# Decoder layer with a mixture of experts: epsilon added on GpSimd, two casts and one split moved in GpSimd's queue

## The diff under test

GpSimd adds epsilon to the variances of the seven pairs of blocks, in place of VectorE, which keeps it for the last two blocks. GpSimd casts the inputs of token blocks 2 and 3 directly behind their splits. It splits the hidden values of shared block 2 only once the second half of the routing weights exists.

```diff
--- before.py
+++ after.py
@@ -1267,8 +1267,14 @@
                 nc.gpsimd.tensor_tensor(hid_parts[:, 1, t], hid_s[:, t % 2], hid_parts[:, 0, t], ALU.subtract).then_inc(sem("hid_lo"), 1)
 
             def finish(i):
-                r = rstd3[:, finals[i][0]:finals[i][-1] + 1]
-                pool.wait_ge(sem("ln3_var"), i + 1)
+                rows_ = slice(finals[i][0], finals[i][-1] + 1)
+                r = rstd3[:, rows_]
+                if len(finals[i]) > 1:
+                    pool.wait_ge(sem("ln3_aggr"), finals[i][-1] + 1)
+                    nc.gpsimd.tensor_scalar(r, mean_var3[:, rows_, 1], EPS, None, ALU.add).then_inc(sem("ln3_var"), 1)
+                    pool.wait_ge(sem("ln3_var"), i + 1)
+                else:
+                    pool.wait_ge(sem("last3_var"), i - len(finals) + 3)
                 nc.gpsimd.tensor_tensor(r, r, expo[:, 0:len(finals[i])], ALU.pow).then_inc(sem("ln3_rstd"), 1)
                 if len(finals[i]) > 1:
                     pool.wait_ge(sem("ln3_rstd"), i + 1)
@@ -1300,12 +1306,13 @@
             inverse_root(3)
             normalise_block(3)
             split_x(2)
+            cast_x(2)
             split_x(3)
-            cast_x(2)
+            cast_x(3)
             finish(0)
             finish(1)
+            pool.wait_ge(sem("weight"), 2)
             split_hidden(2)
-            cast_x(3)
             finish(2)
             finish(3)
             split_hidden(3)
@@ -1571,9 +1578,11 @@
                 dve.wait_ge(sem("ln3_stats"), finals[i][-1] + 1)
                 for b in finals[i]:
                     nc.vector.bn_aggr(mean_var3[:, b], stats3[:, b % 2]).then_inc(sem("ln3_aggr"), 1)
+                if len(finals[i]) > 1:
+                    return
                 dve.wait_ge(sem("ln3_aggr"), finals[i][-1] + 1)
                 r = slice(finals[i][0], finals[i][-1] + 1)
-                nc.vector.tensor_scalar(rstd3[:, r], mean_var3[:, r, 1], EPS, None, ALU.add).then_inc(sem("ln3_var"), 1)
+                nc.vector.tensor_scalar(rstd3[:, r], mean_var3[:, r, 1], EPS, None, ALU.add).then_inc(sem("last3_var"), 1)
 
             def final_rows(i):
                 dve.wait_ge(sem("ln3_rstd"), i + 1)
```

## The computation

```python
def _layernorm(x, axis=-1, eps=1e-05):
    m = jnp.mean(x, axis=axis, keepdims=True)
    v = jnp.var(x, axis=axis, keepdims=True)
    return (x - m) / jnp.sqrt(v + eps)
...
scores = jax.nn.sigmoid((xt @ gate.T).astype(jnp.float32))
_, sel = jax.lax.top_k(scores + expert_bias[None, :], TOP_K)
top_scores = jnp.take_along_axis(scores, sel, axis=1) * ROUTE_SCALE
...
for e in range(NUM_EXPERTS):
    h = jax.nn.silu(xb @ w1e.T) * (xb @ w3e.T)
    oe = (h @ w2e.T).astype(routed.dtype)
    out_r = out_r + jnp.where((expert_ids == e)[:, None], oe, 0.0)
hs = jax.nn.silu(xt @ shared_w1.T) * (xt @ shared_w3.T)
out = hs @ shared_w2.T
out = out.at[token_idx].add(out_r)
...
x = _layernorm(x + _L0_ffn_ref(x, ...), axis=-1)
```

## Where the time went without the edit

| what | us |
|---|---|
| time, median of 3 runs | 743.87 (742.12 to 744.98) |
| the profiled execution's own time | 742.52 |
| its span | 740.7 |
| TensorE busy | 717.5 (97%) |
| VectorE busy | 574.1 (78%) |
| ScalarE busy | 442.1 (60%) |
| GpSimd busy | 379.2 (51%) |
| silu of one expert's columns, ScalarE L1391, mean | 0.375 |
| copy of a turned unit, ScalarE L1397, mean | 0.607 |
| power of the variances, GpSimd L1272, x9, mean | 0.695 |
| addition of epsilon, VectorE L1576, x9, median | 0.169 |

### Its profile

One profiled execution on the slowest core, in us unless ns is written; L12 is line 12 of the kernel. 1 busy time (PEld: TensorE's weight loads), 2 busy tenths in 40 slices (PEclk: granted clock), 3 DMA queues, 4 the chain that ended last, 5 costly groups with the idle time before them and its releaser, 6 DMA issues. The chain is left out here.

```text
span 740.7 us, 17060 instructions
## 1 busy us (share of the span) xinstructions
PE 717.5 (97%) x5874; PEld 396.3 (54%) x5874; DVE 574.1 (78%) x1104; ACT 442.1 (60%) x870; POOL 379.2 (51%) x420
## 2 busy tenths in 40 slices
PE   8899999999999999999999999999989999999897
PEld 3455555555656555565656555565553333335464
DVE  5677768686776868677676868879888999897877
ACT  7834546754444575454458455455458777778686
POOL 2868427483342748333364965555430331377754
PEclk9999999999999999999999999999999999999999
DMA  6695331214642122353212323533004300000001
GB/s 207 187 225 173 85 58 57 57 57 91 174 89 57 57 57 57 88 168 98 52 61 57 87 85 56 108 67 74 1 3 143 104 24 24 23 1 2 29 31 57
DMA packets 34298, 57.91 MB, mean 78 GB/s; under 512 B 7056, under 2 KB 11920, under 8 KB 33680
## 3 DMA queue, kind: packets, MB, share of 16 engines
q1 hardware_dynamic: 33680, 57.08, 30.3%
q10 hardware_dynamic: 576, 0.31, 0.1%
HBM read 54.10 MB, written 2.36 MB: 76 GB/s over the span
## 5 line engine op out<-in xcount | busy, mean ns | idle before, releaser
L303 POOL TENSOR_TENSOR cum_rows<-cum_rows,cum_t 128x512 f32<-128x512 f32 x128 | 136.3, 1075 | 195.3 <-DMA cum_rows<-cum_scratch 195.3
L833 PE MATMUL pring<-xt_hi,w_hi 128*128 (+1 forms) x576 | 171.7, 380 | 0.0
L833 PE MATMUL pring<-xt_lo,w_hi 128*128 (+1 forms) x576 | 171.4, 379 | 0.0
L833 PE MATMUL pring<-xt_hi,w_lo 128*128 (+1 forms) x576 | 171.4, 379 | 0.0
L675 DVE TENSOR_TENSOR bt<-pring,bt 128x512 f16<-128x512 f32 x128 | 88.0, 687 | 69.8 <-ACT bt L460 69.6
L460 ACT CAST bt<-pring 128x512 f16<-128x512 f32 x128 | 74.5, 582 | 112.9 <-PE pring L833 112.5
L679 DVE TENSOR_TENSOR ct<-pring,ct 128x512 f16<-128x512 f32 x128 | 88.1, 688 | 52.6 <-ACT ct L464 52.3
L875 PEld LDWEIGHTS pscore<-ct,bt 128*128 128x128 f16 x1536 | 95.8, 98 | 34.7 <-issue 6.4
L875 PE MATMUL pscore<-ct,bt 128*128 128x128 f16 x1536 | 106.7, 219 | 3.4 <-issue 2.1
L464 ACT CAST ct<-pring 128x512 f16<-128x512 f32 x128 | 74.7, 584 | 52.9 <-PE pring L833 52.9
L833 PEld LDWEIGHTS pring<-xt_lo,w_hi 128*128 128x128 f16 x576 | 56.3, 98 | 68.0
(11 more groups left out here) (172 smaller groups left out, 961.7 us busy)
## 6 DMA issues: line engine op xcount, KB each, us to landing
cum_rows<-cum_scratch SPq DMA_DIRECT2D x32, 1024.0 KB, 8.0
w_raw<-in_w_in SPq DMA_DIRECT2D x35, 256.0 KB, 6.5
q_rows<-in_xt SPq DMA_DIRECT2D x4, 512.0 KB, 11.0
acc<-in_x SPq DMA_DIRECT2D x1, 2048.0 KB, 8.4
vals<-in_vals SPq DMA_DIRECT2D x16, 128.0 KB, 2.1
out<-acc SPq DMA_DIRECT2D x7, 256.0 KB, 2.2
w_raw_e<-in_w_up SPq DMA_DIRECT2D x1, 1024.0 KB, 6.9
w_raw_e<-in_w_gate SPq DMA_DIRECT2D x1, 1024.0 KB, 5.0
```

The lines of the kernel that those rows point to most:

```text
L303: nc.gpsimd.tensor_tensor(rows[:, par, :, q], rows[:, par, :, q], own, ALU.subtract).then_inc(sem("since"), 1)
L833: mm = nc.tensor.matmul(bank[name][:], w[:, c, k, cols], x[:, k, bass.ds(n % TB, 1), :].rearrange("p o n -> p (o n)"), start=(i == 0), sto ...
```

## Measured

Change in run time: -0.44%.

The kernel with the change takes 738.54 us (median of 16 runs, 737.58 to 743.74), the kernel before 742.5 us in 16 runs of its own (741.23 to 746.25). The ratio is 0.9956 with a 95% interval of 0.9941 to 0.997: faster by 0.44%, or 0.0044 x 742.5 = 3.3 us, with 2.2 to 4.4 us as the interval; the two medians are 3.96 us apart, within it.

A forecast was written before the change was run, and what follows sets the result against it. VectorE was taken to set the time between units 12 and 16. Of 1.7 us freed there ScalarE might keep 0.2 us, and additions net of the tail gave 0 to 0.1 us: 743.87 - 1.6 = 742.3 us, range 740.6 to 743.8 us.

The forecast's parts named there:

- The routing chain: VectorE's routing, units 12 to 16: ending two holds by GpSimd's split and cast frees 1.7 us; ScalarE may keep 0.2 us.
- The first epsilon: First pair's epsilon on VectorE, 678.42 us: ending its 1.62 us hold gives next to nothing, the chain running through ScalarE's silu.
- The other additions: Epsilon additions elsewhere on VectorE: some 0.17 us each, mostly off the chain; 0 to 0.1 us gained net of the tail.
- The tail: Kernel end: GpSimd's added instruction of about 0.3 us just uses up the 0.35 us idle before its last power.
- The way to a slower kernel: GpSimd's delayed last normalisation holds the routing instruction at 695.35 us, ScalarE bounds the rest, tail grows 0.5 us: 744.4 us.
- The base: Time of the kernel before the change from which the forecast subtracted its gain: 743.87 us.

The follow-up runs named there:

- Epsilon alone: Kernel before the change, with only the pairs' epsilon moved to GpSimd and its queue otherwise as before: 740.34 us against 742.38 us, ratio 0.9969.
- the moves alone: Kernel before the change, with GpSimd's new order of casts and split, epsilon left on VectorE: 741.46 us against 742.38 us, ratio 0.9979.

## Afterwards

### Why the prediction was partly right

The forecast was 742.3 us, from 743.87 - 1.6 us, with 740.6 to 743.8 us as the range; measured were 738.54 us, below that range, against 742.5 us. A gain was forecast and came, at twice its size: 3.3 us (2.2 to 4.4) by the clocked runs. In the traces the expert stage is 3.54 us shorter, counted from VectorE's aggregation of the last attention statistics to its last normalisation. The main cause is that GpSimd's casts and subtractions of 512 and 1024 columns no longer hold small VectorE instructions on the path. There were three such holds: one of 1.62 us on the first pair's epsilon, whose end gave 1.23 us, and two of about 1 us in the routing chain, whose end gave 1.63 us. The unit numbers below are those of VectorE's multiplications.

- **The routing chain: right.** The forecast took two held instructions, 1.19 and 0.95 us against 0.22 us free, as 1.7 us on the path. Between units 12 and 13 the kernel gained 1.63 us, and both instructions now take 0.23 us. It expected ScalarE to keep 0.2 us; VectorE still leads there, and at most 0.07 us was kept. The place of the split is what counts: with the whole change but without the wait that puts the split behind the weights, its two halves held the two instructions for 0.49 and 1.21 us, and the stage was 1.21 us longer than with it (one execution).
- **The first epsilon: the step that failed.** The forecast saw the hold of 1.62 us and valued it at next to nothing, because "the chain there goes through ScalarE's silu at 679.86 us". It was worth 1.23 us. With nothing changed but this addition's place in VectorE's queue, two units later, it took 0.16 us and the stage became 1.23 us shorter. With the epsilon moved to GpSimd and nothing else changed, unit 12 came 1.24 us sooner. In the kernel before, TensorE stood 1.14 us waiting for unit 7's products, which VectorE started only behind the held addition. The silu named in the chain was unit 8's; unit 7's four were done at 678.92 us, 1.04 us before VectorE began unit 7. Both units' silus increment one semaphore, and the chain view had put VectorE's wait down to a later increment than the one that unit 7 needs.
- **The other additions: under-sized.** Forecast was 0.17 us each, mostly off the path, and 0 to 0.1 us in the sum together with the tail. From unit 13 to unit 16 the gain was 0.41 us, of which 0.25 us is there only when the epsilon moves: with only GpSimd's order changed, that stretch took 6.90 us against 7.06 us before and 6.65 us with the whole change. The last 0.16 us is the routing's last product. It took 0.38 us where one of GpSimd's normalisations had begun 0.33 us ahead of it, and 0.23 us in every kernel where none had begun. Up to unit 31 another 0.18 us came, and 0.09 us behind it. With only GpSimd's order changed, neither did: those stretches took 28.62 and 4.97 us, against 28.59 and 4.97 us before and 28.41 and 4.88 us with the whole change.
- **The tail: right.** The forecast let GpSimd's new addition on the last pair, put at 0.3 us without a row to show it, use up the 0.35 us that its last power had free. It takes 0.24 us, and the chain after runs on GpSimd from it to the last power, with no wait for VectorE in between. The tail didn't become longer: from unit 31 to the last normalisation it takes 4.88 us, against 4.97 us before. Its end, by the chain of waits after (POOLq is the part of GpSimd that starts its instructions):

```profile
732.32 0.24 POOL rstd L1274
...
735.89 0.54 POOL rstd L1278
736.43 0.60 POOLq L1047
...
737.06 0.41 DVE acc L1590
```

- **The way to a slower kernel: it didn't happen.** GpSimd's second normalisation was to take the split's place as what holds the routing. It ended at 696.40 us, 0.15 us before the first of the two routing instructions began, and the tail didn't grow.
- **The parts don't add up.** Epsilon alone shortens the stage by 2.34 us and the moves alone by 1.75 us, in sum 4.09 us against 3.54 us for both. The difference is the routing stretch: without the first hold VectorE reaches the routing earlier against GpSimd's queue and loses less there (3.05 us from unit 12 to 13, against 3.48 us before and 1.85 us after).
- **The base: off by 1.4 us.** The forecast started from 743.87 us, the median of three runs; 16 runs gave 742.5 us. That would have put the figure 1.4 us too high with a right gain as well. Of 29 further runs of the kernel before, the 19 with a granted clock of 0.999 or 1.0 have a median of 742.02 us and the 10 with a lower one 744.6 us, so three runs say little of a change of this size.

The Trainium skill, page "SBUF — State Buffer", section "Who interferes with whom", says that a VectorE instruction with two SBUF inputs contends with a GpSimd instruction that reads SBUF, that one in a two-port mode, which `tensor_scalar` can enter, contends with GpSimd too, and that whoever issues first gets the shared pair of ports for the whole instruction. The traces agree for GpSimd's casts and subtractions: the held instructions end 0.02 to 0.1 us behind the GpSimd instruction, while the multiplication of unit 7, with one of its two tensors in PSUM, and the aggregation, with one input, ran beside the split of input block 2 in 1.09 (four instructions) and 0.24 us. They don't agree for GpSimd's normalisation and its power: VectorE instructions with two SBUF inputs took their free 0.23 us beside these, so there the measurement decides.

### What to carry to other kernels

Look for instructions that take several times as long as their twins of the same shape, and see which engine's instruction ends where they end: the cure may be to move either of the two in its queue. Value such a hold by what the next engine downstream did meanwhile (here TensorE's idle 1.14 us), and check a releaser that the chain names against that engine's own timeline when several units count on one semaphore. When an effect is a few tenths of a per cent, count from an instruction that both traces share, as the stages before it shift by more than the effect.

### What the runs showed of the hardware that was not expected

Not every GpSimd instruction on SBUF holds VectorE for its whole length. After the change VectorE's routing runs beside GpSimd's normalisation of two blocks and its power of the variances. GpSimd's timeline after, then VectorE's:

```profile
690.41 2.43 POOL L1282 TENSOR_SCALAR acc<-acc,mean_var,rstd 128x256 f32<-128x256 f32 x2
692.81 0.23 POOL L1274 TENSOR_SCALAR rstd<-mean_var 128x2 f32<-128x2 f32 x1
693.12 0.73 POOL L1278 TENSOR_TENSOR rstd<-rstd,expo 128x2 f32<-128x2 f32 x1
```

```profile
692.41 0.23 DVE L1501 TENSOR_TENSOR biased<-score,ebias 128x64 f32<-128x64 f32 x1
...
692.93 0.23 DVE L1506 TENSOR_TENSOR equal<-biased,best 128x64 f32<-128x64 f32 x1
693.19 0.23 DVE L1508 TENSOR_TENSOR equal<-equal,earlier 128x64 f32<-128x64 f32 x1
```

Each has two SBUF inputs and takes its free 0.23 us, although GpSimd works on SBUF for nearly all of that time. Beside such normalisations the longest stretching seen was 0.16 to 0.22 us (0.38 against 0.23 us, 0.40 against 0.18 us), against up to 1.45 us beside a cast or a subtraction of 512 or 1024 columns. The addition to the scores took 0.40 us before, and its end, at 691.39 us, fell 0.04 us behind that of a normalisation; after, it ran in 0.18 us in the middle of one. No run here separates the kind of GpSimd's instruction from its size or from the moment at which VectorE's begins.

The first stage, the same instructions in both, took 2.4 us longer in the profiled execution of the kernel after than in that of the kernel before. In the one after, TensorE stood idle for 2.33 us up to 28.26 us; from 28 to 32 us its granted clock was then 0.53 to 0.61, close to the lower of its two levels (1.2 of 2.4 GHz), and 12 small matmuls that take 0.83 us before took 1.44 us. In the one before, the longest idle time there was 1.32 us and the clock stayed at 1.00. By an estimate from these figures, 2 x 0.47 + 2 x 0.39 = 1.7 us of the 2.4 us are the clock's; the rest isn't explained. Meanwhile the same points of the expert stage agree to 0.01 us wherever the kernels do the same.
